# Opening the next batch of attention in the last step of the one in front, with all eight batches written out

### What does this kernel compute?

```python
def _L1_attn_ref(x, Wq, Wk, Wv, Wo, bo, Aq, Bq, Ak, Bk, Av, Bv, Ao, Bo):
    DIM, HEADS, RANK = 128, 16, 16
    HEAD_DIM = DIM // HEADS
    SCALING = 1 / RANK
    SCALE = HEAD_DIM ** (-0.5)
    b, n, c = x.shape
    q = _split_heads(_lora_linear(x, Wq, Aq, Bq), b, n)
    k = _split_heads(_lora_linear(x, Wk, Ak, Bk), b, n)
    v = _split_heads(_lora_linear(x, Wv, Av, Bv), b, n)
    attn = jnp.einsum('bhnd,bhmd->bhnm', q, k) * SCALE
    attn = jax.nn.softmax(attn, axis=-1)
    out = jnp.einsum('bhnm,bhmd->bhnd', attn, v)
    out = out.transpose(0, 2, 1, 3).reshape(b, n, c)
    return _lora_linear(out, Wo, Ao, Bo, bias=bo)
...
x = _layernorm(x + _L0_attn_ref(...))
x = _layernorm(x + _L0_ffn_ref(...))      # int8 weights
x = _layernorm(x + _L1_attn_ref(...))
x = _layernorm(x + _L1_ffn_ref(...))      # 8 experts, top 1, capacity 256
```

### What was edited?

The wait for a batch's data, the load of its flag, the branch on it and its quad 0 of scores move to the last step of the batch in front, ahead of `outputs(b, 14)`; each batch then loads its flag once more at its own start. And all five engines write the eight batches out, with Python numbers for batch and parity, in place of the loop. The first layer and most of the experts keep their loops.

```diff
+def every_batch(eng, body):
+
+    for b in range(BATCH):
+        body(b, b % 2)
...
-            batches(sp, load)
+            every_batch(sp, load)
...
-            def steps(b, par, flag):
+            def read_flag(b, par):
+
+                wait_apart(pe, wide_ready, b + 1)
+                return pe.value_load(wide[0:1, par:par + 1], min_val=0, max_val=1)
+
+            def begin(b, par):
+
+                wait_apart(pe, stack_loaded[par], STACK_LOADS * loads(b, par))
+                flag = read_flag(b, par)
+                with pe.If(flag == 1):
+                    largest(b, par)
+                with pe.Else():
+                    pe.sem_inc(max1_ready, HEADS * NT)
+                    pe.sem_inc(shiftT_ready, 1)
                 scores(b, par, 0, flag)
+
+            def attend(b, par):
+
+                if is_first(b):
+                    begin(0, 0)
+                flag = read_flag(b, par)
                 for v in range(last_step + 1):
                     if v < last_step:
                         scores(b, par, v + 1, flag)
+                    elif not is_last(b):
+                        begin(b + 1, 1 - par)
                     if v:
                         outputs(b, par, v - 1)
                     elif not is_first(b):
                         outputs(b - 1, 1 - par, last_step)
                     between(b, par, v)
-
-            def attend(b, par):
-
-                wait_apart(pe, wide_ready, b + 1)
-                wait_apart(pe, stack_loaded[par], STACK_LOADS * loads(b, par))
-                flag = pe.value_load(wide[0:1, par:par + 1], min_val=0, max_val=1)
-                with pe.If(flag == 1):
-                    largest(b, par)
-                with pe.Else():
-                    pe.sem_inc(max1_ready, HEADS * NT)
-                    pe.sem_inc(shiftT_ready, 1)
-                steps(b, par, flag)
                 if is_last(b):
                     outputs(b, par, last_step)
...
-            batches(pe, layer1)
+            every_batch(pe, layer1)
...
-            batches(dve, layer1)
+            every_batch(dve, layer1)
...
-            batches(act, layer1)
+            every_batch(act, layer1)
...
-            batches(pool, layer1)
+            every_batch(pool, layer1)
```

### Where does the old version spend its time?

How to read it: one execution, slowest core, us unless ns; L and a number is a source line. 1 busy time by engine, 2 the same in 40 slices (tenths; PEclk the granted TensorE clock), 3 DMA queues, 4 the chain that set the end, 5 groups by cost and what they waited for, 6 DMA issues and landing times.

```text
span 488.2 us, 9676 instructions
## 1 busy us (share of the span) xinstructions
PE 416.2 (85%) x3026; PEld 212.2 (43%) x3026; DVE 264.3 (54%) x937; ACT 307.1 (63%) x412; POOL 136.7 (28%) x175
## 2 busy tenths in 40 slices
PE   5999999754997997998997799899899889879990
PEld 3777788631232332243242234234233233457990
DVE  0377775562434585477477167567558226440562
ACT  2666663003699887688886688778789899212320
POOL 6021212213002034123323304504403404450575
PEclk9999998995799998899999799899899899979996
DMA  7590000037291492294394079069049100004760
GB/s 212 130 299 23 21 0 2 2 127 137 94 179 30 140 133 55 91 171 68 113 169 70 29 172 130 31 162 126 29 143 144 31 2 24 4 23 96 219 177 29
DMA packets 38313, 46.83 MB, mean 96 GB/s; under 512 B 7632, under 2 KB 28004, under 8 KB 36464
## 3 DMA queue, kind: packets, MB, share of 16 engines
q1 hardware_dynamic: 36208, 42.99, 41.3%
q0 software_dynamic: 2048, 3.07, 1.9%
HBM read 28.26 MB, written 20.02 MB: 99 GB/s over the span
## 4 chain that ended last, share of the span: by engine, by line
PE 71%; DVE 10%; issue 7%; ACT 5%; SPq 2%; POOL 2%; DMA 1%; POOLq 0%; DVEq 0%; ACTq 0%
PE pv L864 21%; PE unit L830 10%; ACT probs L1526 5%; PE unit L610 4%; PE unit L588 4%; PE misc L725 3%; PE unit L982 3%; PE unit L549 2%; PE unit L597 2%; PE pv L573 2%; PE misc L758 2%; PE misc L770 2%; PE unit L578 2%; PE misc L787 2%; PE misc L733 2%
## 5 line engine op out<-in xcount | busy, mean ns | idle before, releaser
L1526 ACT ACTIVATE probs<-unit 128x1024 f32<-128x1024 f32 x256 | 247.0, 1021 | 70.3 <-PE unit L830 67.7
L864 PE MATMUL pv<-probs,v 128*32 128x512 f32 x1024 | 144.5, 639 | 2.0 <-DVE oT L1210 1.0
L830 PE MATMUL unit<-stack_q,stack_k 32*128 32x512 f32 x512 | 68.3, 523 | 34.3 <-ACT probs L1526 20.3
L830 PEld LDWEIGHTS unit<-stack_q,stack_k 32*128 32x128 f32 x512 | 25.7, 191 | 93.0 <-issue 91.2
L1653 POOL DMA_INDIRECT dispatch<-rows,slot x32 | 32.6, 1018 | 26.3 <-DVE slot L1319 14.8
L1637 POOL TENSOR_TENSOR rstd_t<-eps_t,half_power 128x4 f32<-128x4 f32 x8 | 8.4, 1055 | 110.0 <-DVE eps_b L1240 110.0
L864 PEld LDWEIGHTS pv<-probs,v 128*32 128x32 f32 x1024 | 21.2, 110 | 34.8 <-issue 27.2
L549 PE MATMUL unit<-ident,identb 128*128 128x256 bf16 x230 | 30.0, 292 | 1.2 <-DVE abs_all L1094 0.4
L549 PEld LDWEIGHTS unit<-ident,identb 128*128 128x128 bf16 x230 | 23.3, 104 | 6.3 <-DVE norm_f_moments L277 0.6
L1026 DVE TENSOR_REDUCE neg_max<-unit 128x1 f32<-128x128 f32 (+3 forms) x32 | 15.6, 487 | 18.3 <-PE unit L589 17.4
L610 PE MATMUL unit<-probs,p0T 128*128 128x128 f32 x160 | 24.7, 288 | 0.0
(11 more groups left out here) (194 smaller groups left out, 651.0 us busy)
## 6 DMA issues: line engine op xcount, KB each, us to landing
stack_k<-parts_dram_k SPq DMA_DIRECT2D x56, 128.0 KB, 5.2
stack_q<-parts_dram_q SPq DMA_DIRECT2D x56, 128.0 KB, 9.0
parts_dram_k<-parts_k SPq DMA_DIRECT2D x8, 512.0 KB, 2.8
parts_dram_q<-parts_q SPq DMA_DIRECT2D x8, 512.0 KB, 2.8
dispatch<-empty_row SPq DMA_DIRECT2D x1, 2080.0 KB, 12.1
oT<-in_L_attn_x SPq DMA_DIRECT2D x8, 256.0 KB, 4.2
wi<-in_L_ffn_wi SPq DMA_DIRECT2D x8, 256.0 KB, 3.3
wo<-in_L_ffn_wo SPq DMA_DIRECT2D x8, 256.0 KB, 3.3
```

What stands on the lines that cost most here:

```text
L830: last = nc.tensor.matmul(score_bank(par, u, j), stack_k[rows, par, g, mt * P:(mt + 1) * P], stack_q[rows, par, g, :], start=True, stop=no ...
L864: last = nc.tensor.matmul(pv[QUAD * j:QUAD * (j + 1), :], v1[:, par, mt, g * HPG + j, :], probs[:, (2 * v + j // 2) % DEPTH, j % 2, :], st ...
L1526: nc.scalar.activation(probs[:, w % DEPTH, :, :], unit_of(par, w)[:], ACT.Exp).then_inc(exp1_done, 1)
```

### How fast was the old version?

| what | value |
|---|---|
| three runs | 492.77, 491.99, 488.43 us; median 491.99 us |
| the profiled execution, and its span | 490.04 us, 488.2 us |
| PE busy / ACT busy / DVE busy / POOL busy | 85% / 63% / 54% / 28% of the span |
| instructions | 9,676 |
| exponentials of the second attention (L1526) | 256, median 1,023 ns, first start 117.1 us |
| chain that ended last, by engine | PE 71%, DVE 10%, issue 7%, ACT 5% |
| instruction fetches by DMA | 37 and 20 packets, 0.61 and 0.16 MB |

### What was predicted before the run?

ScalarE's waits for quad 0 at the seams of the second attention were taken to lie on the path that sets the end. 10.2 us from seams plus 2.3 us from the clock gave 12.5 us, so 479.5 us, range 474 to 486.

### Did it help?

The edit saved 4.0% of the run time.

| kernel | median us | runs |
|---|---|---|
| before | 490.21 | 492.77, 491.99, 488.43, 486.71 |
| after | 469.53 | 469.2, 468.62, 469.87, 473.7 |

The change took 20.7 us off, a ratio of 0.9599 with a 95% interval of 0.951 to 0.9689 (ratios here are taken over the undisturbed runs of both kernels, so they differ a little from the ratio of the medians). The profiled execution took 469.2 us with a span of 467.4 us, against 490.04 and 488.2 us.

What follows compares the result with a forecast made beforehand.

Steps and rivals of the forecast that it cites:

- the term for the clock: Second attention, batches 2 and 4: clocks of 0.91 and 0.92 cost 4.0 us; some 2.3 us expected back without the stalls.
- the loop's body: Code inside the four loop batches of the second attention: the prediction gave no gain for writing it out.
- the work at the front: Work ahead of the second attention's first exponential: the prediction gave no gain there.
- The seams, forecast 10.2 us: ScalarE's idle at seven batch boundaries: 15.07 us falls to a floor of 0.69 us each, 10.2 us gone.
- The strongest case against the forecast: Four written-out loop batches might each stall 4.33 us on fetches: 17 us, about 496 us; unlikely, slower by over 1% 0.05.

### Why was the prediction wrong in size and right in direction?

The main cause of the 20.7 us is that the first quad of scores of the next batch (quad 0) now reaches ScalarE before ScalarE runs dry, with no jump back of a loop in front of it. That took 10.6 us of ScalarE's waits out at the seven boundaries between batches (the seams) and, as TensorE's own pauses there became shorter, the half-speed stretches that followed them, about 7 us. The prediction saw the first and gave the second 2.3 us; it forecast 479.5 us, range 474 to 486, and 469.5 us were measured. The step that failed is the term for the clock; two terms that it put at nothing, the loop's body and the work at the front, add about 3 us each. It also counted down from 491.99 us, the median of three runs; with a fourth run the median before is 490.21 us.

**The seams, forecast 10.2 us: right, 10.6 us.** ScalarE's idle time at the seven batch boundaries fell from 15.07 to 4.45 us. It took both parts. With the batches written out alone the 5.33 us at the loop's back edge became 1.32 us, but most seams kept 1.3 to 1.45 us, 10.37 us in all. With quad 0 moved alone the seams came to 5.60 us, but the back edge's issue wait, 4.91 us, turned up in front of quad 1 instead and that batch took 40.52 us.

**The clock, forecast 2.3 us: the term that was mis-sized, about 7 us.** The prediction charged the clock with 4.0 us in batches 2 and 4 alone, took 2.3 us of that as gained, and read the 0.95 of batches 6 and 7 as what the clock does anyhow behind short gaps. Those short gaps of 1.4 to 1.7 us were themselves what the change shortened. In the trace before, the clock fell to 0.50 at the start of batches 2, 4, 5, 6 and 7; after, it fell nowhere in batches 1 to 7. Against a full-clock batch of the same kind the five cost 37.30 - 35.16 = 2.1, 37.00 - 35.16 = 1.8 and 36.53 - 35.16 = 1.4 us in the loop, and 1.1 and 0.5 us behind it (35.55 - 34.41, 32.87 - 32.39): 7.0 us.

What TensorE did there shows why: before, it waited 1.36 to 1.45 us for ScalarE ahead of quad 1 at every seam, soon after a first pause ahead of quad 0 (0.27 to 0.92 us, 4.33 at the jump back). With quad 0 moved, the wait ahead of quad 1 is 0.36 to 0.48 us. In the two kernels that leave quad 0 in its place, 10 of 14 seams were followed by a fall; in the three that move it and add no pause, 1 of 21, behind the loop's jump back (4.91 us of issue). By these traces, one of each kernel, moving quad 0 is what ended the falls, and writing out kept the jump back from causing one.

Two runs bear the size out. In the kernel with the batches written out alone, two batches of identical code took 34.34 us at full clock and 35.50 us at 0.95. With four more flag loads at every seam of the changed kernel, and no loop, the clock fell in all seven batches behind them, four of which lasted 1.3 to 1.7 us longer. The Trainium skill, page "TensorE: Matmul & The Clock Gate", section "What's actually happening", names two states, 1.2 GHz behind idle time and 2.4 GHz under sustained work. In batches 1 to 7 of every run here the traces agree: each low stretch came behind a pause of TensorE, though not each pause was followed by one.

**Code of the loop's body, forecast nothing: about 3 us.** The one full-clock batch of the whole loop took 35.16 us before and a written-out one 34.35 to 34.43 us after (batches 2, 4, 5 and 6), some 0.76 us each in four batches. With quad 0 moved and the loop kept it was 0.57 us (34.97 us), so the term is 2.3 to 3.0 us. Some 2 us of it belong to the other engines: with only TensorE written out, the four loop batches took 1.95 us more than fully written out. Of that, ScalarE's exponentials show 0.23 us a batch (31.03 against 30.80 us busy); which engine holds the rest was not measured.

**New waits in straight code: held for unlikely, and present, though small.** The strongest case against the forecast gave each written-out batch a fetch wait of 4.33 us, 17 us in all. The changed kernel has two new waits inside the last quad, of 1.50 us in batch 1 and 1.30 us in batch 3. Those batches took 36.27 and 35.73 us, 1.2 us more than batch 1 before and 1.3 us more than a full-clock written-out batch, which gives back 2.5 us. The first may be an old wait one step earlier: the seam behind batch 1 took 2.63 us before and 2.66 us with the batches written out alone, 1.0 us or more above its neighbours. The second does not need straight code: with quad 0 moved and the loop kept, batches 3 and 5, then loop batches, had waits of 1.87 and 2.02 us near their ends and took 36.54 and 36.50 us. TensorE stood in issue ahead of both, 1.72 us from 183.1 us on and 0.56 us from 254.2 us on. No instruction packet falls inside either stand: the last ones ahead of them landed at 181.6 and between 252.4 and 252.6 us, and most of the 28 packets of that queue between 117 and 397 us stand near no such wait. With four more flag loads at every seam neither wait is there. The jump back before, 265.7 to 270.1 us, did have one instruction packet in it (queue, packets, MB, share of 16 engines):

```profile
q8 instruction: 1, 0.02, 1.3%
```

So the cause of the two new waits is open, and that a fetch makes up the 4.33 us is argued, not shown. The Trainium skill, page "Advanced Engine Details and Errata", section "ISA Cache", gives the instruction cache lines of 16 KB; the fetches after, 0.57 MB in 35 packets on one queue, come to 16 KB each and agree. That a jump back must load such a block again fits both, and no run here isolates it.

**Ahead of the attention and in its first batch, forecast nothing: 2.9 us.** The first exponential came 1.75 us earlier and batch 0 took 1.1 us less, in code that is almost the same. The profiled execution of the kernel before had a stretch at a clock of 0.79 between 76 and 84 us, at the end of the first layer, where the changed kernel had 1.00, with TensorE busy 8.00 of the 8.00 us, and without a pause in the 10 us ahead of them, so that this fall was not behind a pause. All four further kernels, too, start batch 0 at 114.4 to 115.7 us instead of 117.1. Seven further executions of the kernel before had a median of 488.26 us, 1.8 us less than the profiled one. Whether the change has a part in that is open; there is one trace of the kernel before.

The sum, from the span: 10.6 for the seams + 7.0 for the clock + 3.0 for the loop's body - 2.5 for new waits + 2.9 at the front - 0.2 at the end = 20.8 us.

### What carries over to other kernels?

Price a pause of TensorE twice: once as the wait, and once as the slow work that may follow it. The length of a batch with such a stretch against one of the same code at full clock gives the second (here about 1.2 us behind a pause of 1.36 us, 1.8 and 2.1 us in the batches behind the two longest seams). Batches that ran at 0.95 behind short gaps were a gain still to be had here, not a baseline. Moving one piece of work ahead of a seam hides a wait only up to the length of that piece: here one quad, about 2 us of ScalarE's work, covers the load of one flag (about 0.8 us) and not a jump back of 4.9 us, and only the two changes together kept the clock up.

### What did the runs show of the hardware that was not expected?

- The clock fell behind pauses as short as these, but not always. In the kernel before, TensorE paused 0.64 and 1.45 us at the start of batch 3 and the clock stayed at 1.00; it paused 0.67 and 1.44 us at the start of batch 5 and the clock fell to 0.50. With the batches written out alone, batch 1 fell behind a seam of 0.81 us and batch 7 did not behind one of 1.36 us. In the changed kernel TensorE paused 1.55 us ahead of batch 1 and 1.72 us inside it, and the clock stayed at 1.00.
- Each further load of the flag from SBUF into a register of TensorE, with its wait, added 0.81 us to a seam, the mean of 28 loads, slower work at the lower clock included.
- The jump back over the loop body cost TensorE 4.33 and 4.91 us of issue, with quad 0 in its place and with quad 0 moved, while the jump to the straight code behind the loop left a seam of 1.68 us, no more than inside the loop.
- The kernel with eight batches written out in place of four fetched 59 packets of instructions, against 57.
